# A transformer block on one core: VectorE's work on the second batch partly handed to GpSimd, and two small blocks of work put elsewhere

## The chip, the cores and the metric

The kernel runs on one core of one Trainium2 chip. The metric is the device time of one execution in microseconds (us); the time of a kernel is the median of its runs. Three runs of the kernel before gave 474.55 us (473.31 to 475.71).

## The reference

Eight batches of 1024 tokens with 128 features go through one block. All numbers are float32.

```python
x = x + attn(layernorm(x))      # attn below; normalizes once more inside
x = x + moe(layernorm(x))

def attn(x):
    h = conv(layernorm(x) * gamma + beta)   # real part of a complex decaying filter along the tokens,
                                            # plus a start value carried in from before
    x1 = h + x
    return x1 + silu(layernorm(x1) * gamma + beta, w1, b1) @ w2 + b2   # 128 -> 512 -> 128

def moe(x):                                 # 8 experts, the best 2 of each token
    p, e = softmax(top2(x @ router))
    return sum(p[k] * (gelu(x @ mw1[e[k]] + mb1[e[k]]) @ mw2[e[k]] + mb2[e[k]]) for k in (0, 1))
```

The filter is a geometric sequence of complex numbers. So the convolution can be computed as two real scans: rotate the input by a table of angles, run a first-order recurrence with a real decay, and rotate back.

## The kernel before, in words

The five engines run five hand-written instruction streams that meet at semaphores; nothing is scheduled by a tool. The order of the lines in each stream is the order of execution on that engine.

**Start.** SyncE loads the parameters, the first batch and the weights. GpSimd makes constants (`decay`, `sort_constants`) and the scales of the first normalizations (`x0_scales`). VectorE builds the angle tables (`tables`): `in_re`, `in_im` for the rotation of the input and `out_re`, `out_im` for the rotation back. ScalarE folds gamma into the weights; TensorE folds the biases of the experts (`s_fold` counts its six steps, which use slot 11 of the work area, `diag2`, as an input).

**The dense part, per batch b.** ScalarE normalizes the input (`x0_norm`), TensorE turns it so that features are partitions and tokens run along the free axis (`hn_turn`), and ScalarE copies it to `u` (`conv_input`, 128x1024, semaphore `s_u`). VectorE then does: `rotate_re` and `rotate_im` (L1139, L1144: `vr = u * in_re`, `vi = u * in_im`, the second raises `s_ui`), `scans` (L1150, L1152: two recurrences; L1153, L1155: rotation back) and `convolution` (L1160, a subtraction). TensorE turns the result back (`conv_turn`, L801), VectorE adds it to the normalized input and takes the moments (`x1_sum`: L1118, L1088, L1094), GpSimd makes scale and shift of them (`x1_scales`: L540 to L543), ScalarE normalizes (`x1_norm`, L631), TensorE turns (`h2_turn`), ScalarE makes the high half of a split for fp32r products (`high`, L638), VectorE the low half (`low`, L1164), and TensorE runs the two layers (`mlp_up`, L813 to L815, and `mlp_down`, L829). A second chain in the same loop normalizes the result (`x2_stats`, `x2_scales`, `x2_norm`), routes it, and VectorE chooses the two experts (`choose`) and the place of each token in a sorted buffer in HBM (`positions`); GpSimd stores the rows there with indirect DMAs.

**Order across batches.** `iteration(i)` on each engine mixes stages of batches i-2 to i+4. Ahead of the loop, VectorE runs batches 0 and 1 by hand: rotations and scans of batch 0, `weights`, `convolution(0)`, the rotations and scans of batch 1 around `x1_sum(0)` and the moments of batch 2, `low(0)`, `convolution(1)`.

`weights` (L1310 to L1315) makes the low halves of the split of w1 and b2 and the bias of the first layer. `pair_facts` (L1215 to L1222) computes, for each of the 28 pairs of experts, a packed number that tells which experts they are; it is first needed by the table of tiles.

**The table of tiles.** After six batches are placed, VectorE and TensorE make a table that says which rows of the sorted buffer form a tile of one pair of experts: `tile_numbers` (L1228 to L1232), a product on TensorE (`tile_sums`, L902), `tile_windows`, two more products (`tile_facts`, L907, L908), `tile_table`. In the last iteration (i = 7) TensorE waits for that table before it turns the next batch (`xm_turn`).

**The expert part.** 91 tiles of 128 rows: SyncE loads a tile, TensorE turns it and runs the two experts of its pair, VectorE adds the biases and weights the two results, GpSimd stores the rows with indirect DMAs. The last two batches are still routed while the first 20 tiles run.

Of the kernel before, what the change touches and what calls it, by code (L numbers as in the profile page):

```python
# [61 lines left out]
def block_moe_kernel(nc, x, cols, w1, w2, b2, router, mw1, mw2, out):  # L62
# [13 lines left out]
    with ctx, nc.allow_low_precision(reason="counts of at most 64 are whole in bf16"):  # L76
# [26 lines left out]
        def slot(k):  # L103
            return work[:, k, :]
# [12 lines left out]
        diag = work[:, 9:11, :].rearrange("p a b -> p (a b)")  # L117
        diag2 = slot(11)
        ring = [mw1_sb[:, k * 2 * EF:(k + 1) * 2 * EF] for k in range(RING)]
        b2_rows, b2_lo = work[0:2, 12, 0:HALF], work[0:2, 12, HALF:LENGTH]  # L120
# [322 lines left out]
        def _(pool):  # L443
# [133 lines left out]
            x0_scales(1)  # L577
            sort_constants()
            x1_scales(0)
            x0_scales(2)  # L580
# [23 lines left out]
        def _(a):  # L604
# [30 lines left out]
            def high(b):  # L635
                a.wait_ge(s_t3, b + 1)
                after(a, s_up, b * 2 * FC)
                s_.activation(h_hi[:, :], turn_p[:, :], ACT.Copy).then_inc(s_hi, 1)  # L638
# [407 lines left out]
        def _(v):  # L1046
# [17 lines left out]
            def then(ins):  # L1064
                v.wait_ge(s_vo, mark(ins))
# [80 lines left out]
            def scans(b, rotated):  # L1146

                decay = decay_factor.to_broadcast([128, LENGTH])
                v.wait_ge(s_vo, rotated)
                then(d.tensor_tensor_scan(vr, decay, vr, start_v[:, 0:1], ALU.mult, ALU.add))  # L1150
                v.wait_ge(s_ui, b + 1)
                d.tensor_tensor_scan(vi, decay, vi, start_v[:, 1:2], ALU.mult, ALU.add).then_inc(s_vi, 1)  # L1152
                then(d.tensor_tensor(vr, vr, out_re, ALU.mult))  # L1153
                v.wait_ge(s_vi, b + 1)
                d.tensor_tensor(vi, vi, out_im, ALU.mult).then_inc(s_ti, 1)  # L1155
# [118 lines left out]
            def iteration(i):  # L1274
# [20 lines left out]
                if live(b2):  # L1295
                    scans(b2, rotated)
                if chosen_b == EARLY_BATCHES - 1:
                    tile_numbers(0)
                    tile_windows(0)
                    tile_table(0)  # L1300
# [108 lines left out]
            rotate_im(0)  # L1409
            scans(0, rotated)  # L1410
            weights()
            convolution(0)
            rotated = rotate_re(1)
            x1_sum(0)
            rotate_im(1)
            x_moments(2, x_statistics(2))
            scans(1, rotated)
            low(0)
            convolution(1)
            x_moments(3, x_statistics(3))  # L1420
            iteration(0)
            pair_facts()
            for i in range(1, LAST + 1):
# [106 lines left out]
```

## Time and profile before

| | |
|---|---|
| time, median of 3 runs (lowest to highest) | 474.55 us (473.31 to 475.71) |
| the profiled execution, its own time | 476.17 us |
| its span, first to last instruction | 474.4 us |
| mean granted TensorE clock | 0.933 of full speed |
| busy: TensorE matmul / VectorE / ScalarE / GpSimd | 383.8 / 357.3 / 321.7 / 269.4 us |
| share of the chain that ended last: TensorE, VectorE, ScalarE, "issue", GpSimd, DMA | 46%, 26%, 6%, 6%, 4%, 2% |

No engine is busy throughout; the kernel is a chain that passes from engine to engine. The chain that ended last is found by walking back from the last instruction, at each step to what released it. It begins with VectorE's tables, runs through VectorE and its partners for the first batches, then along TensorE. "idle before" in a row is the time in which the engine waited ahead of that instruction, with the one that ended the wait.

### The profile page before, as it was taken

The page shows a single profiled execution, that of the slowest core. Times are in us where ns is not written, and L with a number is a line of the kernel's source. Part 1 is how long each engine was busy: PE and PEld are TensorE (multiplying, and loading weights), DVE is VectorE, ACT ScalarE, POOL GpSimd, SP SyncE. Part 2 cuts the span into 40 slices and gives each one's busy share as a digit, 9 for nine tenths or more (in the row PEclk, how much of TensorE's full clock was granted, in tenths as well). Part 3 has the DMA queues.
Part 4 walks back from the last instruction along what each step waited for, and adds up shares of the span by engine and source line. Part 5 has one row for each costly group of instructions (what it writes and reads, how often), then busy time and mean ns, then how long its engine had stood idle before and what let it go on. Part 6 is the DMA issues. An engine that isn't in the chain of part 4 may idle for free.

```text
span 474.4 us, 11387 instructions
## 1 busy us (share of the span) xinstructions
PE 383.8 (81%) x2812; PEld 341.9 (72%) x2812; DVE 357.3 (75%) x1329; ACT 321.7 (68%) x773; POOL 269.4 (57%) x331
## 2 busy tenths in 40 slices
PE   1264179979888889897978598949999999999990
PEld 1232158678767768685857597949999999999990
DVE  7999989978999999995461748644777777777770
ACT  5772387878878879776543834735777777777750
POOL 6970737453888787575452237773554555455541
PEclk9995569989999999999997979997999999999996
DMA  7659000000020202020214123423333333333200
GB/s 244 168 158 316 35 1 1 1 1 2 12 84 1 89 9 94 2 87 29 76 38 137 32 66 124 136 88 105 108 100 96 102 105 113 98 108 107 80 4 0
DMA packets 33283, 37.42 MB, mean 79 GB/s; under 512 B 5254, under 2 KB 29331, under 8 KB 33092
## 3 DMA queue, kind: packets, MB, share of 16 engines
q1 hardware_dynamic: 27236, 23.56, 17.1%
q0 software_dynamic: 5984, 13.13, 8.0%
q8 instruction: 26, 0.43, 0.4%
q14 instruction: 37, 0.30, 0.2%
HBM read 19.52 MB, written 18.92 MB: 81 GB/s over the span
## 4 chain that ended last, share of the span: by engine, by line
PE 46%; DVE 26%; ACT 6%; issue 6%; POOL 4%; DMA 2%; DVEq 0%; POOLq 0%; ACTq 0%; SPq 0%
PE up_p L985 14%; PE down_p L1002 7%; PE up_p L1002 7%; PE down_p L829 5%; DVE stats L1088 4%; PE turn_p L801 4%; ACT rows L658 3%; DVE work L1152 2%; ACT work L631 2%; DVE work L1150 2%; PE route_p L867 2%; PE down_p L994 2%; DVE mom L1094 2%; POOL scale L542 1%; DMA out<-result,out_id 1%
## 5 line engine op out<-in xcount | busy, mean ns | idle before, releaser
L588 POOL DMA_INDIRECT out<-result,out_id x91 | 89.6, 985 | 83.3 <-DVE result L1466 57.7
L560 POOL DMA_INDIRECT sorted_rows<-rows,pos x64 | 77.3, 1208 | 41.2 <-DVE pos L1207 23.8
L985 PE MATMUL up_p<-xt,work 128*128 128x128 f32 x728 | 98.5, 279 | 1.2 <-ACT work L775 0.8
L985 PEld LDWEIGHTS up_p<-xt,work 128*128 128x128 f32 x728 | 90.3, 195 | 1.9 <-issue 1.4
L760 ACT ACTIVATE hid_t<-up_p 128x512 f32<-128x512 f32 x91 | 54.3, 597 | 54.0 <-PE up_p L985 53.4
L775 ACT ACTIVATE work<-mw_c 128x256 f32 x182 | 65.7, 414 | 1.0 <-issue 0.9
L829 PEld LDWEIGHTS down_p<-w_sb,work 128*128 128x128 f32 x512 | 61.2, 194 | 5.1 <-issue 4.8
L829 PE MATMUL down_p<-w_sb,work 128*128 128x128 f32 x512 | 64.0, 279 | 0.0
L801 PE MATMUL turn_p<-ident,work 128*128 128x128 f32 x192 | 29.6, 305 | 29.6 <-ACT work L644 11.3
L618 ACT ACTIVATE work<-up_p,b_all 128x512 f32<-128x512 f32 x64 | 41.5, 680 | 16.8 <-PE up_p L815 16.7
L801 PEld LDWEIGHTS turn_p<-ident,work 128*128 128x128 f32 x192 | 25.1, 158 | 35.9 <-ACT work L644 12.3
L1002 PE MATMUL down_p<-mw_sb,hid_t 128*128 x368 | 49.9, 279 | 0.1
L1002 PE MATMUL up_p<-mw_sb,hid_t 128*128 x360 | 48.7, 279 | 1.0 <-DVE result L1466 1.0
L1002 PEld LDWEIGHTS down_p<-mw_sb,hid_t 128*128 128x128 f32 x368 | 46.0, 196 | 0.4 <-issue 0.4
L1002 PEld LDWEIGHTS up_p<-mw_sb,hid_t 128*128 128x128 f32 x360 | 44.6, 195 | 1.3 <-issue 1.2
L631 ACT ACTIVATE work<-work,shift,scale 128x128 f32<-128x128 f32 x64 | 25.5, 481 | 26.1 <-POOL shift L543 26.1
L755 ACT ACTIVATE xt<-down_p,one_col 128x128 f32<-128x128 f32 x91 | 32.9, 362 | 10.8 <-PE down_p L994 10.8
L1442 DVE SCALAR_TENSOR_TENSOR biased<-b_all,tin 128x128 f32<-128x128 f32 x91 | 32.2, 353 | 9.9 <-issue 9.9
L1449 DVE SCALAR_TENSOR_TENSOR biased<-b_all,tin,biased 128x128 f32<-128x128 f32 x91 | 32.0, 352 | 3.2 <-issue 1.1
L813 PE MATMUL up_p<-h_lo,w_hi 128*128 128x512 f32 x64 | 29.0, 452 | 4.2 <-DVE h_lo L1164 3.0
L994 PE MATMUL down_p<-ident,tin 128*128 128x128 f32 x91 | 25.4, 279 | 7.5 <-DMA tin<-sorted_rows 5.4
L1460 DVE SCALAR_TENSOR_TENSOR biased<-down_p,tin,biased 128x128 f32<-128x128 f32 x46 | 16.1, 351 | 20.2 <-PE down_p L1002 18.1
(237 smaller groups left out, 772.3 us busy)
## 6 DMA issues: line engine op xcount, KB each, us to landing
tin<-sorted_rows SPq DMA_DIRECT2D x91, 136.0 KB, 2.1
resid<-in_x SPq DMA_DIRECT2D x8, 512.0 KB, 3.6
sorted_rows<-zeros SPq DMA_DIRECT2D x29, 136.0 KB, 2.1
out<-result,out_id POOLq DMA_INDIRECT x91
work<-in_mw SPq DMA_DIRECT2D x1, 1024.0 KB, 6.3
sorted_rows<-rows,pos POOLq DMA_INDIRECT x64, 2.5
work<-in_w SPq DMA_DIRECT2D x1, 256.0 KB
w_sb<-in_w SPq DMA_DIRECT2D x1, 256.0 KB
```

Source lines behind the costliest of these rows:

```text
L560: g.indirect_dma_start(sorted_dram, bass.IndirectOffsetOnAxis(pos[b % 2][:, j:j + 1], 0), rows[b % ROWBUFS][:, j, :], None).then_inc(s_sor ...
L588: g.indirect_dma_start(out_rows, bass.IndirectOffsetOnAxis(out_id[k][:, :], 0), result[k][:, :], None, bounds_check=TOKENS - 1, oob_is_err ...
L618: s_.activation(half(silu[c % 2], h), up_p[k % 3][:, :], ACT.Silu, bias=b1_all[:, c:c + 1])\
L631: last = s_.activation(h2[:, j, :], x1[b % 2][:, j, :], ACT.Identity, bias=shift1[:, j:j + 1], scale=scale1[:, j:j + 1])
L755: s_.activation(xt[s % 2][:, :], xt_p, ACT.Identity, bias=one_col[:, :]).then_inc(s_xs, 1)
L760: s_.activation(hid_t[s % 2][:, :], mid_p[s % 2][:, :], ACT.Gelu).then_inc(s_gelu, 1)
L775: last = s_.activation(ring[s % RING][:, k * EF:(k + 1) * EF], mw1_c[:, bass.ds(at[k], EF)], ACT.Copy)
L801: last = t.transpose(turn_p[:, j * TILE:(j + 1) * TILE], src(j), ident[:, :])
L829: last = t.matmul(down_p[:, j * D:(j + 1) * D], silu[c % 2][:, j * TILE:(j + 1) * TILE], w2_sb[:, c, :], start=False, stop=c == FC - 1, sk ...
L985: last = t.matmul(mid_p[s % 2][:, c * TILE:(c + 1) * TILE], ring[s % RING][:, c * 128:(c + 1) * 128], xt[s % 2][:, :], start=True, stop=True)
L994: t.transpose(xt_p, tin[s % INS][:, 0:D], ident[:, :]).then_inc(s_xt, 1)
L1002: last = t.matmul(y_p[s % 2][:, e * D:(e + 1) * D], hid_t[s % 2][:, c * 128:(c + 1) * 128], mw2_sb[:, bass.ds(at, D)], start=c % EC == 0, ...
```

## The change

Three edits.

1. The rotations of batch 1 are no longer done by VectorE. GpSimd does them behind its constants, into two slots of the work area that are unused at that time (11 and 14), the imaginary one first; the real one waits until TensorE has read slot 11 for the last time (`s_fold` at 6). The scans of batch 1 then read those slots and write `vr`, `vi`.
2. VectorE's `weights` moves from ahead of `convolution(0)` to behind the moments of batch 0, and the moments of batch 2 move ahead of `x1_sum(0)`. Since `weights` reads a tile that `high(0)` overwrites, `high(0)` on ScalarE waits for `s_wsplit`, which `weights` raises.
3. `pair_facts` moves from between iterations 0 and 1 to iteration 7, right ahead of `tile_numbers(0)`.

```diff
+        spare_rotated = slot(11), slot(14)
...
             sort_constants()
+            pool.wait_ge(s_u, 2)
+            pool.wait_ge(s_tab, 1)
+            g.tensor_tensor(spare_rotated[1], u, in_im, ALU.mult)
+            pool.wait_ge(s_fold, 6)
+            g.tensor_tensor(spare_rotated[0], u, in_re, ALU.mult).then_inc(s_ui, 1)
             x1_scales(0)
             x0_scales(2)
...
             def high(b):
                 a.wait_ge(s_t3, b + 1)
+                if b == 0:
+                    a.wait_ge(s_wsplit, 1)
                 after(a, s_up, b * 2 * FC)
...
             def scans(b, rotated):
 
                 decay = decay_factor.to_broadcast([128, LENGTH])
-                v.wait_ge(s_vo, rotated)
-                then(d.tensor_tensor_scan(vr, decay, vr, start_v[:, 0:1], ALU.mult, ALU.add))
+                if rotated:
+                    v.wait_ge(s_vo, rotated)
+                else:
+                    after(v, s_conv, b)
+                    after(v, s_t2, b)
+                    v.wait_ge(s_ui, b + 1)
+                re, im = (vr, vi) if rotated else spare_rotated
+                then(d.tensor_tensor_scan(vr, decay, re, start_v[:, 0:1], ALU.mult, ALU.add))
                 v.wait_ge(s_ui, b + 1)
-                d.tensor_tensor_scan(vi, decay, vi, start_v[:, 1:2], ALU.mult, ALU.add).then_inc(s_vi, 1)
+                d.tensor_tensor_scan(vi, decay, im, start_v[:, 1:2], ALU.mult, ALU.add).then_inc(s_vi, 1)
...
                 if chosen_b == EARLY_BATCHES - 1:
+                    pair_facts()
                     tile_numbers(0)
...
             rotated = rotate_re(0)
             rotate_im(0)
             scans(0, rotated)
+            convolution(0)
+            x_moments(2, x_statistics(2))
+            x1_sum(0)
             weights()
-            convolution(0)
-            rotated = rotate_re(1)
-            x1_sum(0)
-            rotate_im(1)
-            x_moments(2, x_statistics(2))
-            scans(1, rotated)
+            scans(1, None)
             low(0)
             convolution(1)
             x_moments(3, x_statistics(3))
             iteration(0)
-            pair_facts()
             for i in range(1, LAST + 1):
                 iteration(i)
```

The built programs show what stands in a row now. VectorE, before, from behind the first batch's rotation back: `weights` (L1310 to L1315), `convolution(0)` (L1160), the first rotation of batch 1 (L1139), `x1_sum(0)` with its moments (L1118, `stats1`, `mom1`), the second rotation (L1144).

```order
L1310 TENSOR_TENSOR work<-work,h_hi 2x512
L1311 SCALAR_TENSOR_TENSOR b2_hi_lo<-work,ident 2x512
L1313 TENSOR_TENSOR w1_lo<-work,w1_hi 128x512
L1315 TENSOR_TENSOR b1_all<-down_p,par 128x4
L1160 TENSOR_TENSOR work<-work 128x1024
L1139 TENSOR_TENSOR work<-work 128x1024
L1118 TENSOR_TENSOR work<-work,turn_p 128x1024
L1082 MEMSET spare_v 128x1
L1088 BN_STATS stats1<-work 128x6 x8
L1082 MEMSET spare_v 128x1
L1094 BN_AGGR mom1<-stats1 128x2 x8
L1144 TENSOR_TENSOR work<-work 128x1024
```

The same engine in the changed program, where `convolution(0)` (now L1175) and the statistics of batch 2 (`stats0`) stand directly ahead of these rows; the last row is the first scan of batch 1.

```order
L1103 BN_AGGR mom00<-stats0 128x2 x8
L1127 TENSOR_TENSOR work<-work,turn_p 128x1024
L1091 MEMSET spare_v 128x1
L1097 BN_STATS stats1<-work 128x6 x8
L1091 MEMSET spare_v 128x1
L1103 BN_AGGR mom1<-stats1 128x2 x8
L1326 TENSOR_TENSOR work<-work,h_hi 2x512
L1327 SCALAR_TENSOR_TENSOR b2_hi_lo<-work,ident 2x512
L1329 TENSOR_TENSOR w1_lo<-work,w1_hi 128x512
L1331 TENSOR_TENSOR b1_all<-down_p,par 128x4
L1165 SCALAR_TENSOR_TENSOR work<-mag,start_v,work 128x1024
```

`weights` and the first scan now follow the moments `mom1` without anything between, and no rotation is left here.

GpSimd in the changed program, from the last of its constants: the two rotations (L583, L585) stand between them and `x1_scales(0)` (now L542 to L545).

```order
L521 CAST base_t<-base_i 28x1
L522 CAST pair_t<-pair_i 28x1
L583 TENSOR_TENSOR work<-work 128x1024
L585 TENSOR_TENSOR work<-work 128x1024
L542 TENSOR_TENSOR tmp<-mom1,neg_one 128x8
L543 TENSOR_TENSOR tmp<-mom1,eps 128x8
L544 TENSOR_TENSOR scale1<-tmp,neg_half 128x8
L545 TENSOR_TENSOR shift1<-tmp,scale1 128x8
```

The two instructions of 128x1024 are the only new ones on this engine; all others keep their order.

VectorE in the changed program, iteration 7, from the end of `positions(5)` (L1222): the seven instructions of `pair_facts` (now L1230 to L1237) come ahead of `tile_numbers(0)` (now L1243 to L1247).

```order
L1222 TENSOR_REDUCE pos1<-placed 128x8
L1230 TENSOR_SCALAR run_cmp<-run_start,pair_t 28x6
L1231 TENSOR_REDUCE ab_sum<-run_cmp 28x1
L1232 TENSOR_TENSOR run_cmp<-run_cmp,run_weight 28x6
L1233 TENSOR_REDUCE ab_sum<-run_cmp 28x1
L1234 TENSOR_TENSOR ab_sum<-ab_sum,pair_t 28x1
L1235 TENSOR_SCALAR ab_sum<-ab_sum 28x1
L1237 SCALAR_TENSOR_TENSOR facts<-ab_sum 28x1
L1243 COPY cnt<-turn_p 28x1
L1244 TENSOR_SCALAR reached<-thr,cnt 28x64
L1247 TENSOR_REDUCE n_tiles<-reached 28x1
```

Before, these seven stood between `convolution(2)` and `x2_sum(0)`, and `tile_numbers(0)` followed `positions(5)` directly.

## Rows read from the trace of the kernel before

**Rows 1.** The page, chain that ended last, by engine.

```profile
PE 46%; DVE 26%; ACT 6%; issue 6%; POOL 4%; DMA 2%; DVEq 0%; POOLq 0%; ACTq 0%; SPq 0%
```

**Rows 2.** Timeline, VectorE, 36 to 62 us: start, length, instruction, idle before.

```profile
36.62 2.35 DVE L1152 TENSOR_TENSOR_SCAN work<-mag,start_v,work 128x1024 f32<-128x1024 f32 x1
...
41.26 0.67 DVE L1310 TENSOR_TENSOR work<-work,h_hi 2x512 f32<-2x512 f32 x1
...
43.31 1.20 DVE L1160 TENSOR_TENSOR work<-work 128x1024 f32<-128x1024 f32 x1
...
46.57 1.22 DVE L1118 TENSOR_TENSOR work<-work,turn_p 128x1024 f32<-128x1024 f32 x1 [0.73 <-PE turn_p L801]
...
49.61 0.54 DVE L1094 BATCH_NORM_AGGREGATE mom<-stats 128x2 f32<-128x6 f32 x7
50.07 1.19 DVE L1144 TENSOR_TENSOR work<-work 128x1024 f32<-128x1024 f32 x1
51.19 0.29 DVE L1088 BATCH_NORM_STATS2 stats<-resid 128x6 f32<-128x128 f32 x1
...
53.42 2.32 DVE L1150 TENSOR_TENSOR_SCAN work<-mag,start_v,work 128x1024 f32<-128x1024 f32 x1
...
60.42 1.22 DVE L1164 TENSOR_TENSOR h_lo<-turn_p,h_hi 128x1024 fp32r<-128x1024 f32 x1
```

**Rows 3.** Timeline, GpSimd, 24 to 75 us.

```profile
24.57 1.19 POOL L512 CAST strict_b<-strict 128x128 bf16<-128x128 f32 x1
...
50.24 1.08 POOL L540 TENSOR_TENSOR tmp<-mom,neg_one 128x8 f32<-128x8 f32 x1 [17.02 <-DVE mom L1094]
...
53.30 0.20 POOL L543 TENSOR_TENSOR shift<-tmp,scale 128x8 f32<-128x8 f32 x1
53.59 2.15 POOL L529 TENSOR_TENSOR var_eps<-mom,eps 128x8 f32<-128x8 f32 x1
```

**Rows 4.** Timelines, ScalarE and TensorE, 34 to 60 us.

```profile
34.72 1.20 ACT L624 ACTIVATE work<-turn_p,par 128x1024 f32<-128x1024 f32 x1 [0.73 <-DVE work L1144]
...
53.53 3.18 ACT L631 ACTIVATE work<-work,shift,scale 128x128 f32<-128x128 f32 x8 [12.66 <-POOL shift L543]
58.78 1.02 ACT L638 ACTIVATE h_hi<-turn_p 128x1024 fp32r<-128x1024 f32 x1 [2.06 <-PE turn_p L801]
...
36.46 3.78 PE L968 MATMUL up_p<-work,ones_f 128*128 128x512 f32 x4 [4.39 <-ACT mw_c L718]
```

**Rows 5.** Groups by shape, GpSimd, 13 to 22 us: busy us, mean ns of one, idle before.

```profile
L530 POOL TENSOR_TENSOR tmp<-mom,neg_one 128x8 f32<-128x8 f32 x2 | 0.4, 208 | 0.0
L529 POOL TENSOR_TENSOR var_eps<-mom,eps 128x8 f32<-128x8 f32 x2 | 0.4, 200 | 0.1
L534 POOL TENSOR_TENSOR shift<-tmp,scale 128x16 f32<-128x16 f32 x2 | 0.4, 220 | 0.2
```

**Rows 6.** Groups by shape, VectorE, 24 to 27 us.

```profile
L1364 DVE TENSOR_TENSOR work<-low_high 128x1024 f32<-128x1024 f32 x1 | 1.3, 1311 | 0.0
...
L1363 DVE TENSOR_TENSOR work<-work 128x1024 f32<-128x1024 f32 x1 | 1.2, 1225 | 0.0
```

**Rows 7.** Timelines, VectorE, ScalarE and TensorE, 83 to 97 us.

```profile
83.58 0.21 DVE L1215 TENSOR_SCALAR run_cmp<-run_start,pair_t 28x6 f32<-28x6 f32 x1
...
85.83 1.20 DVE L1118 TENSOR_TENSOR work<-work,turn_p 128x1024 f32<-128x1024 f32 x1
...
94.96 1.24 ACT L618 ACTIVATE work<-up_p,b_all 128x512 f32<-128x512 f32 x2
...
94.61 0.40 PE L815 MATMUL up_p<-h_hi,w_lo 128*128 128x512 f32 x1
```

**Rows 8.** Timelines, VectorE and TensorE, 243 to 249 us.

```profile
243.63 0.21 DVE L1232 TENSOR_REDUCE n_tiles<-reached 28x1 f32<-28x64 f32 x1
...
244.35 0.21 PE L902 MATMUL turn_p<-n_tiles,strict 28*28 28x1 f32 x2
...
248.68 1.97 PE L801 MATMUL turn_p<-ident,rows 128*128 128x128 f32 x8 [1.46 <-DVE mask L1270]
```

## The prediction, made before the change was run

> **What bounds the kernel now.** The chain that ended last says where a microsecond counts: TensorE 46%, VectorE 26% [rows 1]. It shows no engine that is the bound everywhere, so I read each edit in its own stretch. VectorE's timeline from 36 to 62 us comes next [rows 2]: its instructions stand one behind the other, 0.73 us of idle ahead of `x1_sum(0)` apart, until `low(0)` at 60.42. What follows `low(0)` (first product on TensorE, turn of batch 1, `x1_sum(1)`) waits for it, so the start of `low(0)` measures the first two edits: a shift of it is a shift of the whole. Other engines have their part in it. ScalarE has `h_hi` ready at 58.78 + 1.02 = 59.80 [rows 4], only 0.62 ahead of `low(0)`; that side begins at the end of the moments, 49.61 + 0.54 = 50.15 [rows 2], and passes through four small GpSimd instructions that end at 53.30 + 0.20 = 53.50 [rows 3]. Call the end of the moments M: scale and shift are there at M + 3.35, and `h_hi` another 59.80 - 53.50 = 6.30 later.
>
> **How the two engines share.** GpSimd's rows tell the rest. A multiplication of 8 columns takes 1.08 us at 50.24 and 2.15 us at 53.59, where an undisturbed one takes 0.20 [rows 3, 5]. The first ends when VectorE's rotation ends (50.07 + 1.19 = 51.26), the second with the scan (53.42 + 2.32 = 55.74) [rows 2]. So GpSimd waits out a VectorE instruction that reads two SBUF operands, and gets in between two of them. It also costs VectorE something: L1364, ahead of which a cast of 128 columns was let in [rows 3], took 1.311 us where L1363 took 1.225 [rows 6], 0.086 more, or 0.67 ns a column of that one-operand instruction.
>
> **Edit 1: what it removes and adds.** Removed from VectorE are two multiplications of 1.2 us. Added are the same two on GpSimd, 128x1024 with two operands. No row has that size. By rows 5 the step from 8 to 16 columns adds 220 - 208 = 12 to 220 - 200 = 20 ns, so 1.5 to 2.5 ns a column; I take the middle, 2.0, and so 1024 x 2.0 = 2.05 us for which VectorE is kept out (call it H). The lower end for H is the cast's 0.67 ns, 0.69 us; the upper one 2.5 ns, 2.56 us. The price on GpSimd's own page, 4497 ns for 2048 columns (the Trainium skill, "GPSIMD Engine Reference", Performance versus the Vector engine), halves to an estimate of 2.25 us, which would make the sum 477.8; no run here shows that size yet.
>
> When do they run? The first waits for `u` of batch 1: 34.72 + 1.20 = 35.92 [rows 4]. VectorE is then in the first scan of batch 0, and behind it waits on a semaphore before its second, at 36.62 [rows 2]. I expect GpSimd to take that gap, and the second scan to start H later. The second rotation waits for TensorE's last reading of slot 11, 36.46 + 3.78 = 40.24 [rows 4]; with the second scan now from 38.7 to 41.0 it gets in behind that, or one instruction later, and holds VectorE again. Both holds lie ahead of `convolution(0)`, on the path. Behind the two rotations only `x1_scales(0)` queues on GpSimd, not due before 52.
>
> That a hold lasts the whole instruction is not in a row, since the longest such reading here is 128 columns. If the two engines shared and each slowed, VectorE would lose perhaps half of H. The Trainium skill ("SBUF — State Buffer", Who interferes with whom) speaks for the full price: an operation that reads through the shared ports keeps them to its end, and a VectorE instruction with two SBUF operands wants the same ones. By that rule the sum stays at 477.4; by sharing it would be 475.4.
>
> **Edits 1 and 2 on the path.** `convolution(0)` follows the rotation back directly: 41.26 + 2H, for 1.20 us. The moments of batch 2 take 53.42 - 51.19 = 2.23 us; TensorE turns batch 0 under them, so the 0.73 of idle goes. `x1_sum(0)` then starts at 41.26 + 2H + 1.20 + 2.23 = 44.69 + 2H, and M = 44.69 + 2H + (50.15 - 46.57) = 48.27 + 2H. Behind M comes `weights`, 43.31 - 41.26 = 2.05 us [rows 2], and the scan, from M + 2.0 to M + 4.3. This costs the other side: before, M was followed by 1.2 us of rotation and then by statistics, which read one operand, and the shift slipped in just ahead of the scan. Now the shift comes due during the scan (the four instructions cannot be done in 2.0 us: M + 3.35 even before) and ends with it, at M + 4.35. So `h_hi` is ready at M + 4.35 + 6.30 and `low(0)` starts at M + 10.7, while VectorE itself is ready at M + 2.0 + (60.42 - 53.42) = M + 9.0 and will wait 1.7 us. **low(0) = 48.27 + 2H + 10.7 = 58.97 + 2H**, a move of 2H - 1.45: with H = 2.05, **+2.65 us**; at the ends -0.07 and +3.67.
>
> The new wait of `high(0)` for `s_wsplit` is covered: `weights` ends at M + 2.0, `high(0)` is due at M + 9.6; without that cover it would add what `weights` is late. Loads and stores keep their order.
>
> **Edit 3.** At its old place the chain stood in `pair_facts` (83.58) until `x1_sum(2)` at 85.83 [rows 7]; 1.12 us go, of which up to 0.95 reach the scales of batch 2. They lead to ScalarE's `silu` at 94.96, whose two inputs end with TensorE's product at 94.61 + 0.40 = 95.0 [rows 7]. That product does not move, so it is late next, and I take 0.45 of gain. At the new place the chain runs through the table of tiles. The count `n_tiles` was ready at 243.84, TensorE's sum began at 244.35 behind other products [rows 8]: 0.5 of cover. The remaining 1.12 - 0.5 = 0.6 delays everything up to the turn at 248.68, for which TensorE waits already. With the semaphore's way I take 0.65. Together **+0.2 us**; the ends are -0.95 + 0.65 = -0.3 and +1.1 (no gain, no cover).
>
> **Sum.** +2.65 + 0.2 = +2.85. The profiled execution itself took 476.17 us, 1.6 above the median, so I carry differences only: 474.55 + 2.85 = **477.4 us**.
>
> **Rivals.**
> *VectorE never waits.* Only GpSimd gives way, as every long wait in rows 3 shows; the cast's 0.086 us would be something else. Then H = 0 and the rotations finish under the statistics, but the shift still waits out the scan: -1.45 + 0.2, 473.3 us. Against it is rows 6.
> *No conflict at long readings.* The same place, with neither side held: the waits of rows 3 would belong to short instructions alone. `low(0)` is then bound by VectorE itself, at 48.27 + 9.0 = 57.3, a move of -3.1; with edit 3, 471.6 us: faster. It needs H near zero and a shift that does not wait; with the shift waiting, the move is negative only for H under 0.7. Rows 3 speak against it plainly.
> *Shared reading.* H about 1.0: -1.45 + 2.05 + 0.2 = +0.8, 475.4 us. A change that isn't what it says is no rival: the programs' order shows all three edits.
>
> **How the numbers follow.** A measurement of this kernel can tell about 0.5%, 2.4 us. The forecast (both engines hold, H from rows 5) gets 0.62, with a range of its own from 474.2 (H = 0.69, edit 3 at -0.3) to 479.3 (H = 2.56, edit 3 at +1.1). It is slower by over 0.5% from H = 1.8 on, so 0.50 of the 0.62 lie there and 0.12 within. Shared reading gets 0.10 and "VectorE never waits" 0.13, both within 0.5%; no conflict 0.10, faster. The last 0.05 is for what no row shows, 0.03 faster and 0.02 slower. So faster 0.13, same 0.35, slower 0.52. The range runs from 473.0, which takes in VectorE never waiting at 473.3 and 0.3 of edit 3, to 479.3; outside are no conflict and the rest, 0.15.
>
> **What would show it.** In VectorE's timeline: the second scan of batch 0 starting or ending about 2 us late, another delay of 2 us before `convolution(0)`, `x1_sum(0)` at about 48.8. In GpSimd's: two rotations, and a shift (L545) that ends with the first scan of batch 1. `low(0)` at about 63.1 with an idle of 1.7 ahead of it, released by ScalarE. In iteration 1, `x1_sum(2)` about 1 us closer to `x2_sum(0)`; in iteration 7, TensorE idle some 0.6 us ahead of `tile_sums`. If the scans keep their starts and `low(0)` comes before 59, the hold on VectorE is wrong, and with it the sign. If `low(0)` is right and the end is not, the cause lies behind it, where I take every shift as carried in full.

## The result, and the profile after

| | before | changed |
|---|---|---|
| time, median (lowest to highest; runs) | 474.35 us (473.31 to 475.71; 10) | 479.64 us (478.59 to 481.06; 10) |
| the profiled execution, its span | 476.17 us, 474.4 us | 479.18 us, 477.4 us |
| mean granted TensorE clock | 0.933 | 0.926 |

The ratio is 1.0114, with a 95% interval of 1.0098 to 1.013: slower by 5.3 us. The forecast was 477.4 us, so the sign is right and the size is not; 479.64 also lies 0.3 us above the range.

The two profiled executions differ by 3.0 us only. The one of before is 1.8 us above its median, and the excess lies at its end: from the last row of the table of tiles (`mask`) to the last instruction it took 225.95 us, the changed one 224.47. So the traces are compared by milestones, each counted from the start of the first scan of batch 0 (34.24 us before, 33.79 changed):

| us behind the first scan | before | changed | later by |
|---|---|---|---|
| `x1_sum(0)` | 12.33 | 14.52 | 2.19 |
| `low(0)` | 26.18 | 31.05 | 4.87 |
| `x1_sum(1)` | 32.19 | 36.34 | 4.15 |
| TensorE's turn of the rows in iteration 1 | 65.09 | 68.78 | 3.69 |
| `low(2)` | 71.15 | 74.82 | 3.67 |
| `mask`, end of the table of tiles | 214.21 | 219.14 | 4.93 |

Nearly all of the loss is there when the first batch reaches `low(0)`. The timeline of VectorE, GpSimd and ScalarE in the changed kernel, 35 to 66 us, shows how (start, length, instruction, idle before):

```profile
35.55 2.72 POOL L583 TENSOR_TENSOR work<-work 128x1024 f32<-128x1024 f32 x1 [2.78 <-ACT work L631]
36.16 4.26 DVE L1167 TENSOR_TENSOR_SCAN work<-mag,start_v,work 128x1024 f32<-128x1024 f32 x1
39.87 2.68 POOL L585 TENSOR_TENSOR work<-work 128x1024 f32<-128x1024 f32 x1 [1.60 <-PE up_p L977]
40.34 3.29 DVE L1168 TENSOR_TENSOR work<-work 128x1024 f32<-128x1024 f32 x1
...
48.31 1.19 DVE L1127 TENSOR_TENSOR work<-work,turn_p 128x1024 f32<-128x1024 f32 x1
...
51.31 0.54 DVE L1103 BATCH_NORM_AGGREGATE mom<-stats 128x2 f32<-128x6 f32 x7
51.77 0.65 DVE L1326 TENSOR_TENSOR work<-work,h_hi 2x512 f32<-2x512 f32 x1
51.94 0.55 POOL L542 TENSOR_TENSOR tmp<-mom,neg_one 128x8 f32<-128x8 f32 x1 [9.39 <-DVE mom L1103]
52.45 0.20 POOL L543 TENSOR_TENSOR tmp<-mom,eps 128x8 f32<-128x8 f32 x1
...
52.73 4.86 POOL L544 TENSOR_TENSOR scale<-tmp,neg_half 128x8 f32<-128x8 f32 x1
53.12 0.67 DVE L1329 TENSOR_TENSOR w_lo<-work,w_hi 128x512 fp32r<-128x512 f32 x1
53.73 0.14 DVE L1331 TENSOR_TENSOR b_all<-down_p,par 128x4 f32<-128x4 f32 x1
53.80 2.33 DVE L1165 TENSOR_TENSOR_SCAN work<-mag,start_v,work 128x1024 f32<-128x1024 f32 x1
56.16 2.35 DVE L1167 TENSOR_TENSOR_SCAN work<-mag,start_v,work 128x1024 f32<-128x1024 f32 x1
57.66 0.85 POOL L545 TENSOR_TENSOR shift<-tmp,scale 128x8 f32<-128x8 f32 x1
...
58.55 3.19 ACT L638 ACTIVATE work<-work,shift,scale 128x128 f32<-128x128 f32 x8 [18.13 <-POOL shift L545]
...
63.79 1.02 ACT L647 ACTIVATE h_hi<-turn_p 128x1024 fp32r<-128x1024 f32 x1 [2.06 <-PE turn_p L810]
...
64.84 1.23 DVE L1179 TENSOR_TENSOR h_lo<-turn_p,h_hi 128x1024 fp32r<-128x1024 f32 x1 [3.92 <-ACT h_hi L647]
```

Read it from the top. The second scan of batch 0 takes 4.26 us instead of 2.35 [rows 2], and the rotation back behind it 3.29 instead of the 1.20 that the same line takes for batch 1. Above each stands a GpSimd rotation that had begun to wait before it. These are the two holds, 1.91 and 2.09 us. Then look at the four small instructions behind the moments, L542 to L545, and at the last of the four in [rows 3]. There it ended 3.35 us behind the moments. Here the moments end at 51.85 and the shift at 58.51, 6.66 later: the third instruction, a power of 8 columns, lasts 4.86 us. It waits through two instructions of `weights` and the whole first scan. That scan ends at 53.80 + 2.33 = 56.13, VectorE pauses for 0.03 us until 56.16, and the power ends 1.46 us later, at 57.59. The shift then waits out the second scan (56.16 + 2.35 = 58.51). ScalarE follows in its usual 6.30 us (58.51 to 64.81), and VectorE stands idle for 3.92 us ahead of `low(0)`.

The chain that ended last has moved in the same direction, from VectorE (26% in [rows 1]) towards ScalarE (6% there). But 7% of the span are 33 us, far more than this stretch lost, so this line only shows that the chain takes another path:

```profile
PE 53%; DVE 19%; ACT 9%; issue 5%; POOL 3%; DMA 1%; DVEq 0%; POOLq 0%; ACTq 0%; SPq 0%
```

In iteration 7 the moved `pair_facts` stands in the table's chain. Timeline of the changed kernel, VectorE and TensorE, 246 to 254 us:

```profile
246.40 0.21 DVE L1230 TENSOR_SCALAR run_cmp<-run_start,pair_t 28x6 f32<-28x6 f32 x1
...
247.96 0.21 DVE L1247 TENSOR_REDUCE n_tiles<-reached 28x1 f32<-28x64 f32 x1
...
248.23 0.21 PE L911 MATMUL turn_p<-n_tiles,strict 28*28 28x1 f32 x2 [0.58 <-DVE n_tiles L1247]
...
250.71 0.61 PE L916 MATMUL turn_p<-inside,facts 28*128 28x20 f32 x2 [2.27 <-DVE inside L1270]
251.16 0.59 PE L917 MATMUL turn_p<-inside,valid_b 28*128 28x20 f32 x2
```

TensorE now waits 0.58 us for the count, where it used to be busy [rows 8].

### The profile page after: what moved, and what is told of

Same layout as the page of the kernel before. It is cut to its first block, busy times and chain, and to the rows that moved or that the text cites. A ratio compares the mean times of both kernels' runs of the same rounds, so it can differ in the third digit from the quotient of the medians.

```text
span 477.4 us, 11389 instructions
## 1 busy us (share of the span) xinstructions
PE 383.4 (80%) x2812; PEld 342.2 (72%) x2812; DVE 359.5 (75%) x1327; ACT 321.8 (67%) x773; POOL 274.0 (57%) x333
## 4 chain that ended last, share of the span: by engine, by line
PE 53%; DVE 19%; ACT 9%; issue 5%; POOL 3%; DMA 1%; DVEq 0%; POOLq 0%; ACTq 0%; SPq 0%
PE up_p L994 17%; PE down_p L1011 8%; PE up_p L1011 8%; PE down_p L838 5%; PE turn_p L810 4%; DVE stats L1097 3%; ACT rows L667 3%; ACT work L638 2%; PE down_p L1003 2%; PE route_p L876 2%; POOL scale L544 2%; DVE work L1167 2%; PE up_p L822 1%; DVE work L1165 1%; DVE mom L1103 1%
## 5 line engine op out<-in xcount | busy, mean ns | idle before, releaser
L994 PE MATMUL up_p<-xt,work 128*128 128x128 f32 x728 | 100.2, 282 | 0.9 <-ACT work L784 0.8
L994 PEld LDWEIGHTS up_p<-xt,work 128*128 128x128 f32 x728 | 91.9, 198 | 1.7 <-issue 1.1
L810 PE MATMUL turn_p<-ident,work 128*128 128x128 f32 x192 | 28.3, 296 | 34.9 <-ACT work L638 13.6
L810 PEld LDWEIGHTS turn_p<-ident,work 128*128 128x128 f32 x192 | 24.1, 154 | 41.1 <-ACT work L638 14.0
L1011 PE MATMUL up_p<-mw_sb,hid_t 128*128 x360 | 48.8, 279 | 0.0
L1473 DVE SCALAR_TENSOR_TENSOR biased<-up_p,tin,biased 128x128 f32<-128x128 f32 x45 | 15.8, 351 | 21.4 <-PE up_p L1011 21.3
```

What stands on the lines that cost most here:

```text
L810: last = t.transpose(turn_p[:, j * TILE:(j + 1) * TILE], src(j), ident[:, :])
L994: last = t.matmul(mid_p[s % 2][:, c * TILE:(c + 1) * TILE], ring[s % RING][:, c * 128:(c + 1) * 128], xt[s % 2][:, :], start=True, stop=True)
L1011: last = t.matmul(y_p[s % 2][:, e * D:(e + 1) * D], hid_t[s % 2][:, c * 128:(c + 1) * 128], mw2_sb[:, bass.ds(at, D)], start=c % EC == 0, ...
```

## The experiments

Times stand beside runs of the kernel before on the same chip. "low(0)", "low(2)" and "mask" are the milestones of the table above, in us behind the first scan.

| run | what it is | median us (runs) | ratio to before, 95% | low(0) | low(2) | mask |
|---|---|---|---|---|---|---|
| before | | | | 26.18 | 71.15 | 214.21 |
| changed | all three edits | 479.64 (10) | 1.0098 to 1.013 | 31.05 | 74.82 | 219.14 |
| e1 | edit 3 alone | 473.93 (12) | 0.9978 to 1.0014 | 26.18 | 69.05 | 213.37 |
| e2 | edit 1 alone | 479.71 (6) | 1.0089 to 1.0139 | 30.72 | 75.61 | 218.40 |
| e3 | edit 2 alone | 477.83 (6) | 1.0051 to 1.0099 | 29.33 | 74.29 | 217.09 |
| e4 | changed, rotations later | 474.63 (12) | 0.999 to 1.0031 | 27.06 | 69.95 | 214.30 |
| e5 | changed, moments of batch 2 behind `x1_sum(0)` | 477.16 (6) | 1.005 to 1.0095 | 29.22 | 72.89 | 217.23 |
| e6 | before, `pair_facts` in iteration 6 | 474.11 (12) | 0.9977 to 1.0013 | 26.18 | 70.43 | 213.27 |
| e7 | one rotation on GpSimd, new order, facts as in e6 | 471.45 (11) | 0.9939 to 0.9971 | 24.32 | 68.52 | 211.33 |
| e8 | as e7, both rotations on VectorE | 472.94 (12) | 0.9962 to 1.0003 | 25.34 | 68.24 | 211.29 |
| e9 | changed, a gap behind `weights` | 477.25 (6) | 1.0045 to 1.0092 | 28.87 | 73.09 | 217.39 |
| e10 | before, two extra reads on GpSimd | 474.36 (1) | | 27.79 | 71.16 | 213.95 |
| e11 | as e7, facts at their old place | 472.72 (12) | 0.9949 to 0.9983 | 24.32 | 68.82 | 212.08 |

**e1: edit 3 alone.**

```diff
                 if chosen_b == EARLY_BATCHES - 1:
+                    pair_facts()
                     tile_numbers(0)
...
             iteration(0)
-            pair_facts()
             for i in range(1, LAST + 1):
```

> Edit 3 alone on the kernel before: pair_facts stands in iteration 7 ahead of the table of tiles, nothing else is changed. Theory: at the old place 1.0 us is gained (the changed kernel's x1_sum(2) followed x2_sum(0) 1.27 us later, where 1.13 us and 1.1 us of pair_facts stood before), at the new place about 1.2 us are lost ahead of the table (its last row moved from 3.22 us late to 4.48 us late in the changed kernel), of which some may be regained behind it. So 474.0 to 475.0 us, no change that can be told. Rival: the 2.3 us by which the two medians differ more than the two profiled executions come from edit 3, through the table and the tiles behind it: then 476 us or more.

The time does not move: a ratio of 0.9996. In the trace `x1_sum(2)` comes 1.0 us earlier, but TensorE's turn of the rows in iteration 1 only 0.50. `low(2)` is 2.10 earlier: the other 1.6 us are TensorE's clock, shown under e6. At `mask` 0.84 are left, so from `low(2)` to `mask` 1.26 us are lost, by the new place or what comes with it.

**e2: edit 1 alone** (the rotations on GpSimd, `weights` and the moments where they were).

```diff
             sort_constants()
+            pool.wait_ge(s_u, 2)
+            pool.wait_ge(s_tab, 1)
+            g.tensor_tensor(spare_rotated[1], u, in_im, ALU.mult)
+            pool.wait_ge(s_fold, 6)
+            g.tensor_tensor(spare_rotated[0], u, in_re, ALU.mult).then_inc(s_ui, 1)
             x1_scales(0)
...
             convolution(0)
-            rotated = rotate_re(1)
             x1_sum(0)
-            rotate_im(1)
             x_moments(2, x_statistics(2))
-            scans(1, rotated)
+            scans(1, None)
```

> Edit 1 alone: GpSimd rotates batch 1 as in the changed kernel, but VectorE keeps weights ahead of convolution(0) and the moments of batch 2 behind x1_sum(0), and pair_facts stays at its old place. Theory: the second scan and the first rotation back of batch 0 are each 2.0 us longer, as in the changed kernel, so convolution(0) starts about 47.3, x1_sum(0) 50.6, the moments end at M = 54.1. Behind M stand 2.2 us of statistics that read one operand, so the four GpSimd instructions take about 2.4 us; if the shift gets in ahead of the scan, low(0) starts at 63.3 (+2.9, 477.3 us), if it just misses it, at 65 (+4.6, 479 us). Rival (no loss behind M worth the name, all of the loss is in the two holds, 4 us): low(0) 63.3 too, but then the changed kernel should not be slower than this one by more than 1 us.

It is as slow as the whole change. The holds are the same (scan 4.25 us, rotation back 3.29), so `x1_sum(0)` comes 4.0 us later than before: the rotation that was taken from ahead of it had been filling a wait for TensorE, which now shows as 2.06 us of idle. The power runs beside statistics, undelayed at 1.66 us, but the shift comes 0.10 us behind the start of the scan at 56.71 and ends with it.

**e3: edit 2 alone** (the order, with both rotations still on VectorE, behind `weights`).

```diff
             scans(0, rotated)
-            weights()
             convolution(0)
-            rotated = rotate_re(1)
+            x_moments(2, x_statistics(2))
             x1_sum(0)
+            weights()
+            rotated = rotate_re(1)
             rotate_im(1)
-            x_moments(2, x_statistics(2))
             scans(1, rotated)
```

> Edit 2 alone: VectorE rotates both batches itself, weights stands behind the moments of batch 0, followed by the two rotations and the scans of batch 1; moments of batch 2 ahead of x1_sum(0); pair_facts at its old place. GpSimd does no rotation, so no hold. Theory: M = 48.3 us, earlier than before by 1.9, but behind M VectorE reads two operands without a gap for 4.4 us, so the third of GpSimd's four instructions waits as in the changed kernel until the first scan ends (about 55) and the shift until the second ends (about 57.3): h_hi at 63.6, low(0) at 63.7 (+3.2), 477.5 us, with VectorE idle some 4 us ahead of low(0). Rival (the holds alone cost time, the order behind M is harmless): low(0) at 59.6 (-0.8), 473.6 us, no idle.

No large instruction runs on GpSimd here, and yet `low(0)` comes 3.15 us later. Timeline of e3, VectorE and GpSimd, 47 to 64 us:

```profile
48.80 7.13 POOL L542 TENSOR_TENSOR scale<-tmp,neg_half 128x8 f32<-128x8 f32 x1
...
49.87 1.20 DVE L1141 TENSOR_TENSOR work<-work 128x1024 f32<-128x1024 f32 x1
51.00 1.21 DVE L1146 TENSOR_TENSOR work<-work 128x1024 f32<-128x1024 f32 x1
52.14 2.33 DVE L1152 TENSOR_TENSOR_SCAN work<-mag,start_v,work 128x1024 f32<-128x1024 f32 x1
54.51 2.35 DVE L1154 TENSOR_TENSOR_SCAN work<-mag,start_v,work 128x1024 f32<-128x1024 f32 x1
56.00 0.85 POOL L543 TENSOR_TENSOR shift<-tmp,scale 128x8 f32<-128x8 f32 x1
```

The power waits past the end of the first scan (54.47), through two more instructions of `weights`, two rotations and the scan: 7.13 us. `x1_sum(0)` was 1.81 us earlier than before, all of it lost to this wait and more. So the longer wait belongs to the order alone and needs no rotation on GpSimd.

**e4: the changed kernel with its rotations held back until `convolution(0)`.**

```diff
             pool.wait_ge(s_tab, 1)
+            pool.wait_ge(s_conv, 1)
             g.tensor_tensor(spare_rotated[1], u, in_im, ALU.mult)
```

> The changed kernel with one more wait: GpSimd starts its two rotations only when convolution(0) is done, so they run beside statistics and a sum that read one SBUF operand. Theory: both holds go (second scan 2.35 us, first rotation back 1.20 us), rotations take 2.1 us each and end before M; M = 48.3, but the wait behind M stays as in the changed kernel (shift 6.7 us behind M): low(0) at 61.3, 3.6 us earlier than in the changed kernel, 475.5 to 476 us by the medians. Rival 1 (the rotations hold VectorE wherever they run): x1_sum(0) or the statistics become longer and nothing is gained, 479.6 us. Rival 2 (the wait behind M is a consequence of the holds and goes with them): low(0) at 58 to 59, 473 us or less.

One line takes back 1% (ratio 1.0011 instead of 1.0114). Timeline of e4, VectorE and GpSimd, 36 to 62 us:

```profile
36.28 2.35 DVE L1168 TENSOR_TENSOR_SCAN work<-mag,start_v,work 128x1024 f32<-128x1024 f32 x1
38.55 1.20 DVE L1169 TENSOR_TENSOR work<-work 128x1024 f32<-128x1024 f32 x1
...
42.44 2.36 POOL L584 TENSOR_TENSOR work<-work 128x1024 f32<-128x1024 f32 x1 [9.56 <-DVE work L1176]
...
44.75 2.35 POOL L586 TENSOR_TENSOR work<-work 128x1024 f32<-128x1024 f32 x1
...
48.84 4.86 POOL L544 TENSOR_TENSOR scale<-tmp,neg_half 128x8 f32<-128x8 f32 x1
```

Both rotations now run beside statistics, which read one operand, and beside `x1_sum(0)`, whose second operand is the accumulator tile `turn_p`. They take 2.35 us each and hold nobody: scan and rotation back have their old lengths, and `low(0)` comes 3.99 us earlier than in the changed kernel, the sum of the two holds. The late power (4.86 us) is still there, with 3.91 us of idle ahead of `low(0)`: although `x1_sum(0)` comes 1.81 us earlier than in the kernel before, `low(0)` comes 0.88 later. The median is below the 475.5 to 476 us that I expected. At `low(2)` the profiled execution is 4.87 us ahead of the changed one, 0.88 more than at `low(0)`; in iteration 1 TensorE kept its full clock (see e6).

**e5: the changed kernel with the moments of batch 2 behind `x1_sum(0)`,** so that statistics follow the moments of batch 0 and not `weights`.

```diff
             convolution(0)
-            x_moments(2, x_statistics(2))
             x1_sum(0)
+            x_moments(2, x_statistics(2))
             weights()
```

> The changed kernel with one move: the moments of batch 2 stand behind x1_sum(0), ahead of weights, instead of ahead of x1_sum(0). The holds stay. Theory: behind M there are now 2.2 us of statistics that read one operand, so the third GpSimd instruction runs at once (1.65 us) and the shift waits only for the first instruction of weights, M + 2.9 instead of M + 6.7. x1_sum(0) starts 14.4 us behind the first scan's start (14.5 in the changed kernel), low(0) 29.2 us behind it (31.05 in the changed kernel, 26.2 before), now when VectorE itself is ready and with no idle. So 1.9 us less than the changed kernel, 477.7 us. Rival (the long third instruction has another cause, such as GpSimd's state behind the rotations): it stays at about 4.9 us, low(0) moves little, 479.6 us or more.

The power takes 1.66 us, the shift ends at 54.87 and `low(0)` starts with no idle ahead of it, 1.83 us earlier than in the changed kernel. The place behind M is what decides. The next small multiplication, L532, is the one that now waits, 3.52 us from inside `weights` to the end of the first scan, where nothing hangs on it.

**e6: the kernel before with `pair_facts` ahead of `low(7)` in iteration 6,** where VectorE has idle time.

```diff
                     tile_table(0)
+                if i == LAST - 1:
+                    pair_facts()
                 if live(b1):
...
             iteration(0)
-            pair_facts()
```

> The kernel before with pair_facts moved to iteration 6, ahead of low(7), where VectorE waited 6.75 us for h_hi; nothing else. Theory: the gain at the old place as in edit 3 alone (x1_sum(2) 1.0 us earlier, and 2.1 us from low(2) on, since TensorE's clock then stays at its higher level in iteration 1) and no loss ahead of the table, whose last row comes 2.1 us earlier than before: 472.5 us. Rival: the table is late for another reason than pair_facts, so its row comes only 0.8 us earlier, as with edit 3 alone: 473.9 us.

This missed. The place is free, as expected: `x1_sum(2)` comes 1.23 us earlier, the turn of the rows and `low(2)` 0.72, `mask` 0.94. But the time does not move (0.9995). I had taken all of e1's 2.10 us at `low(2)` for the edit's; 1.6 of them were TensorE's clock. The busy time by stretches, from the turn of the rows to the sixth product behind it, first e6, then e1 (columns: stretch, its length, busy us and instructions of PE, PEld, DVE, ACT, POOL, granted clock, share of DMA and GB/s):

```profile
98.30:101.50 3.20, 3.20 (x15) 2.56 (x16) 3.15 (x3) 1.72 (x2) 1.93 (x2) 0.69 0.00 0
```

```profile
98.50:100.90 2.40, 2.38 (x15) 1.98 (x16) 2.37 (x3) 1.25 (x2) 1.97 (x2) 1.00 0.00 0
```

The same work takes 3.2 us at a mean clock of 0.69 (2.4 GHz at first, 1.2 GHz from the third product on: 0.63 us a product) and 2.4 us at 1.00 (2.4 GHz throughout: 0.39 us a product), and the turn behind it shows the same difference. The kernel before, the changed one and e7 have the lower clock there too (0.70, 0.61, 0.68), e1, e4 and e8 do not (1.00). Ahead of the stretch TensorE had been busy and then idle for 2.06 us, in e1, e4 and e6 alike. So this idle time does not tell the two apart, and what does stays open.

**e7: what the reasons so far would build.** `convolution(0)`, `weights`, `x1_sum(0)` and the moments of batch 2 in this order; only one rotation goes to GpSimd, held until `weights` is done; the facts as in e6.

```diff
+            pool.wait_ge(s_wsplit, 1)
+            g.tensor_tensor(spare_rotated[1], u, in_im, ALU.mult).then_inc(s_ui, 1)
             x1_scales(0)
...
-            weights()
             convolution(0)
-            rotated = rotate_re(1)
+            weights()
             x1_sum(0)
-            rotate_im(1)
             x_moments(2, x_statistics(2))
+            rotated = rotate_re(1)
             scans(1, rotated)
```

> A version meant to keep the gains: convolution(0), weights (under TensorE's turn), x1_sum(0), moments of batch 2, the real rotation on VectorE, scans; GpSimd does only the imaginary rotation, when weights is done, beside x1_sum(0) and its statistics; pair_facts ahead of low(7). Theory: no hold, x1_sum(0) 10.4 us behind the first scan's start, moments done 3.6 later, the third GpSimd instruction runs under the moments of batch 2, the shift gets in behind the real rotation; low(0) 24.3 us behind the first scan's start (26.2 before), and pair_facts gives 1.0 to 2.1 us: 470.6 to 471.7 us. Rival (GpSimd's rotation holds VectorE beside a sum that takes one operand from PSUM): x1_sum(0) becomes longer, low(0) at 26 or later, 472.5 us or more.

471.45 us, faster than the kernel before by 0.45% (0.29 to 0.61%), and than the changed one by 8 us. Timeline of e7, VectorE and GpSimd, 44 to 59 us:

```profile
44.22 1.20 DVE L1126 TENSOR_TENSOR work<-work,turn_p 128x1024 f32<-128x1024 f32 x1
44.39 2.35 POOL L584 TENSOR_TENSOR work<-work 128x1024 f32<-128x1024 f32 x1 [11.53 <-DVE w_lo L1324]
...
48.30 1.66 POOL L544 TENSOR_TENSOR scale<-tmp,neg_half 128x8 f32<-128x8 f32 x1
...
49.94 1.19 DVE L1147 TENSOR_TENSOR work<-work 128x1024 f32<-128x1024 f32 x1
50.03 1.16 POOL L545 TENSOR_TENSOR shift<-tmp,scale 128x8 f32<-128x8 f32 x1
...
58.21 1.22 DVE L1173 TENSOR_TENSOR h_lo<-turn_p,h_hi 128x1024 fp32r<-128x1024 f32 x1
```

`weights` fills the wait for TensorE, the GpSimd rotation lies beside `x1_sum(0)`, the power beside statistics, and the shift waits only for VectorE's own short rotation. `low(0)` starts with no idle, 1.86 us earlier than before.

**e8: e7 with both rotations on VectorE.**

```diff
             x_moments(2, x_statistics(2))
             rotated = rotate_re(1)
+            rotate_im(1)
             scans(1, rotated)
```

> The same as the version with one rotation on GpSimd, but VectorE does both rotations, ahead of the scans. Theory: GpSimd's shift comes due during the first rotation and finds no gap between two rotations and the scan that stand back to back; it waits for the end of the first scan, so low(0) starts 27.2 us behind the first scan's start (26.2 before) with VectorE idle ahead of it; with pair_facts 473.5 us. Rival (a GpSimd instruction gets in between any two instructions of VectorE): low(0) at 25.4, no idle, 471.8 us.

I was wrong here and the rival right: `low(0)` at 25.34. Timeline of e8, VectorE and GpSimd, 49 to 60 us:

```profile
49.86 1.19 DVE L1141 TENSOR_TENSOR work<-work 128x1024 f32<-128x1024 f32 x1
49.96 1.16 POOL L543 TENSOR_TENSOR shift<-tmp,scale 128x8 f32<-128x8 f32 x1
50.97 1.22 DVE L1146 TENSOR_TENSOR work<-work 128x1024 f32<-128x1024 f32 x1
```

`x1_sum(1)` and the turn of the rows are 1.3 us later than in e7, yet `low(2)` and `mask` agree with e7's, since e8's execution had the full clock in iteration 1 (1.00 against 0.68). The medians are 1.5 us apart, and 472.94 lies between the two times that I had written down (473.5, rival 471.8). The shift did get in between two rotations (it ends at 51.12), at the same border, L1141 to L1146, at which the power of e3 was passed over. So "a waiting GpSimd instruction never gets in between two-operand instructions that follow directly" is too strong.

**e9: the changed kernel with two semaphore waits on VectorE between `weights` and the scan.** They open a small gap there.

```diff
             weights()
+            v.wait_ge(s_wsplit, 1)
+            v.wait_ge(s_b1, 1)
             scans(1, None)
```

> The changed kernel, in which VectorE waits for the end of its own weights (two semaphores that weights raises) before the scans of batch 1: a gap of some 0.1 us where before two instructions stood back to back. Theory (GpSimd's third instruction starves because VectorE leaves no gap between the end of its moments and the end of the first scan): it is served in that gap, about 2.0 us behind M, ends at M + 3.6; the shift still waits for the end of the first scan, M + 4.4, so low(0) starts 28.9 us behind the first scan's start (31.05 in the changed kernel), VectorE idle 1.7 us ahead of it. That is the sum as it was predicted, 477.4 us. Rival (the third instruction waits for something else, such as VectorE's instructions already queued, so a gap does not help): 4.9 us long as before, low(0) at 31.1, 479.7 us.

Timeline of e9, VectorE and GpSimd, 52 to 64 us:

```profile
52.82 2.59 POOL L544 TENSOR_TENSOR scale<-tmp,neg_half 128x8 f32<-128x8 f32 x1
...
53.82 0.14 DVE L1331 TENSOR_TENSOR b_all<-down_p,par 128x4 f32<-128x4 f32 x1
54.05 2.35 DVE L1165 TENSOR_TENSOR_SCAN work<-mag,start_v,work 128x1024 f32<-128x1024 f32 x1
55.49 0.91 POOL L545 TENSOR_TENSOR shift<-tmp,scale 128x8 f32<-128x8 f32 x1
...
62.74 1.22 DVE L1179 TENSOR_TENSOR h_lo<-turn_p,h_hi 128x1024 fp32r<-128x1024 f32 x1 [1.57 <-ACT h_hi L647]
```

A gap of 0.09 us is enough: the power is served in it, at 2.59 instead of 4.86 us, the shift ends with the first scan, and `low(0)` comes 2.18 us earlier, with 1.57 us of idle. This is the picture that the prediction had drawn (shift with the first scan, 1.7 us of idle): `low(0)` comes 2.69 us later than before, where the forecast had 2.65. That the median, 477.25, is close to the forecast's 477.4 is in part luck: the runs of the kernel before beside it stand at 473.78, so the move is 3.5 us, not 2.85.

**e10: how long a hold is.** The kernel before, with a copy of 128x1024 and a multiplication of 128x512 on GpSimd at the place of the rotations; their results are not read.

```diff
             sort_constants()
+            pool.wait_ge(s_u, 2)
+            pool.wait_ge(s_tab, 1)
+            then(g.tensor_copy(slot(14), u))
+            then(g.tensor_tensor(slot(14)[:, 0:HALF], u[:, 0:HALF], in_im[:, 0:HALF], ALU.mult))
             x1_scales(0)
```

> The kernel before with two more instructions on GpSimd behind its constants, whose results nobody reads: a copy of u (128x1024, one operand), then a multiplication of 128x512 (two operands). Both come due during the scans of batch 0. Theory (an instruction of GpSimd holds VectorE for the whole of its reading, in proportion to its length): the copy makes the second scan 0.7 to 1.0 us longer, the multiplication makes the instruction behind that 1.0 us longer (half of 2.0); convolution(0) comes 1.7 to 2.0 us later. Rival (a hold has a fixed price whatever is read): both 2 us, or both 0.1 us as for the cast of 128 columns.

Timeline of e10, VectorE and GpSimd, 35 to 46 us:

```profile
36.34 2.94 DVE L1156 TENSOR_TENSOR_SCAN work<-mag,start_v,work 128x1024 f32<-128x1024 f32 x1
37.22 3.12 POOL L582 TENSOR_TENSOR work<-work 128x512 f32<-128x512 f32 x1
39.20 2.22 DVE L1157 TENSOR_TENSOR work<-work 128x1024 f32<-128x1024 f32 x1
```

The scan is 0.59 us longer (the copy, 0.58 ns a column), the rotation back 1.02 us (512 columns with two operands, 2.0 ns a column). The hold grows with what GpSimd reads, and a fixed price is ruled out. The copy's hold is below the 0.7 to 1.0 us that I expected, and `convolution(0)` comes 1.61 us later behind the first scan, not 1.7 to 2.0.

**e11: e7 with `pair_facts` at its old place** (so e7's diff alone).

> The version with one rotation on GpSimd, but pair_facts at its old place between iterations 0 and 1. Theory: low(0) 24.3 us behind the first scan's start, 1.9 us earlier than before, and carried to the end, 472.4 us; so of the 2.8 us of that version 0.9 come from pair_facts. Rival (the gain of the order is taken back behind low(0), and pair_facts made the 2.8): 474 us.

472.72 us, a ratio of 0.9966 (0.9949 to 0.9983), with `low(0)` again at 24.32: the order and the single rotation carry e7's gain. What the facts add to it (0.9955 against 0.9966) is within the intervals.

## Why the prediction was right in its sign and wrong in its size

- **Both rotations hold VectorE on the path: right.** H was taken at 2.05 us and measured 1.91 and 2.09, at the two places named; e10 shows that it grows with the columns, e4 that it goes when VectorE reads one operand. That rules out "VectorE never waits", "no conflict" and "shared reading" (about 1.0 us a hold). The Trainium skill ("SBUF — State Buffer", Who interferes with whom) states that whoever issues first has the shared ports for its whole instruction; the trace agrees nearly, with holds of 1.91 and 2.09 us for GpSimd instructions that take 2.35 us undisturbed (e4).
- **`x1_sum(0)` at 48.8: right.** That is 14.55 us behind the first scan; measured 14.52.
- **"The shift comes due during the scan and ends with it, at M + 4.35": wrong. This step failed.** I let only the fourth of the four GpSimd instructions be delayed and took the third, the power, at its 1.65 us. Measured, the power itself was kept out until the end of the first scan, the shift ended with the second, at M + 6.66, and that is 2.3 us more than the term says. The steps around it hold: VectorE was ready at M + 9.07 (M + 9.0 forecast), and `h_hi` came 6.30 us behind the shift, as forecast. So `low(0)` moved by 4.87 us instead of 2.65. e3 shows the wait without any rotation on GpSimd, e9 turns it back into the forecast's M + 4.4 and gives the forecast's `low(0)`, e5 takes it away by other work behind M. The step rested on the reading that GpSimd "gets in between two" VectorE instructions. Of the two waits that it was read from, the first ended ahead of statistics, which read one operand. The second ended with a scan (53.42 + 2.32 = 55.74) behind which VectorE pauses for 0.04 us, as the next row of the kernel before shows; between the moments and the end of the first scan the changed kernel has a pause of this kind only ahead of L1327, before the power came due:

```profile
55.78 2.35 DVE L1152 TENSOR_TENSOR_SCAN work<-mag,start_v,work 128x1024 f32<-128x1024 f32 x1
```

- **The upper end of the range** took the bounds of H and edit 3, but none of the delay of the four small instructions. A second scan there (2.35 us on 477.4) would have carried it to 479.8, past the measured time.
- **Every shift carried in full: nearly.** From `low(0)` to `x1_sum(1)` 0.7 us come back, as TensorE's turn behind the first products takes 1.18 us instead of 1.91: its granted clock rose to 2.4 GHz earlier there (0.85 in the turn, 0.50 before), behind six products at a clock of 0.50 in both kernels.
- **Edit 3: the gain right, the cost too small.** The old place gave 0.46: from `x1_sum(1)` to the turn of the rows the delay falls from 4.15 to 3.69, and e1 has 0.50, though `x1_sum(2)` itself gains 1.0; something else was late next, as the step says. From `low(2)` to `mask` 1.26 us are lost, in e1 and in the changed kernel, where 0.65 was forecast. The sum on TensorE comes 0.66 us later behind the product that counts the rows (L906 to L911: 2.74 us; L897 to L902 before: 2.08), as forecast. Two terms were missing: the two products of the table take 0.43 more, at a granted clock of 0.50 where the kernel before had 1.00, and one VectorE instruction ahead of them (L1269) takes 0.45 instead of 0.22. As an edit by itself (e1, 0.9978 to 1.0014) it can't be told from nothing. The clock in iteration 1, worth 1.6 us behind the turn of the rows, had no term at all.
- **`high(0)` waiting for `s_wsplit` at nothing: right.** `weights` ends at 53.87 us, `h_hi` starts at 63.79.

At the table's end the sum stands at +4.93 us, of +5.3 between the medians. The remaining 0.4 us lie behind the table, or are what one execution differs from another; one profile of each cannot tell.

## What to carry to other kernels

Work for GpSimd that reads two operands was free here only beside VectorE instructions that read one SBUF operand: the same two rotations cost 4.0 us in one place and nothing five to seven microseconds later. When small GpSimd instructions lie on the path, put work that reads one operand, or a short wait, behind the result that they start from, and bound the delay of each small one in turn by the time until VectorE's next pause: here that was the whole row of instructions up to its next wait on a semaphore. Before taking work off an engine, look whether it was filling a wait (e2), and put other work into that wait (e7).

## What the hardware showed that I had not expected

A small GpSimd instruction can be passed over by several VectorE instructions in a row. The power of 8 columns (1.65 us alone) waited past three borders between instructions in the changed kernel and e4 (4.86 us) and past five in e3 (7.13 us), and was served as soon as VectorE paused for 0.09 us (e9). By the rule of the Trainium skill ("SBUF — State Buffer", Who interferes with whom), read so that the blocked engine is next when the instruction ahead of it ends, it would have been served at the first border; in these runs it was not. A shift that came 0.10 us behind the start of a rotation was served at the very next border (e8, 1.16 us).

The pauses sort most of this. In the changed kernel, e3 and e4 the power was served behind the first scan, where VectorE waits on a semaphore and pauses for 0.03 to 0.04 us (56.13 to 56.16 in the changed kernel). Between 46 and 66 us of the thirteen traces, no small GpSimd instruction that waited was passed over at a pause of 0.03 us or more. Where the next VectorE instruction started without a pause, both happened. It does not hang on the power: the multiplication L532 of e5 was passed over at three borders, and the power of 16 columns in e7 (L534, 2.90 us alone) was served at one without a pause, at the end of the second scan (4.75 us). All five instructions that were passed over had begun to wait during `weights`. What decides at a border without a pause, these runs do not settle.
